# First attention of an eight-core transformer kernel: scores made twice, once with the keys on the partitions

## The edit

The first attention gets a class of its own; the other two attention stages keep the old code. The scores are made as before, but only to take their maxima. The maxima, negated and split in two bfloat16 parts, are turned by one transpose for each batch element. The scores are then made again, transposed (77 keys on the partitions), and a second, bfloat16 matmul on top of each adds the negated maximum into the same PSUM region. ScalarE takes the exponentials of two banks at a time straight from PSUM. The values are multiplied as before, and 16 more matmuls with a block of ones give the sums, in the place where each is needed; VectorE inverts and multiplies 128x128 values. The sums over rows, the subtraction, GpSimd's multiplication, the 16 transposes and their copies are gone from this stage.

```diff
+class TurnedAttention:
+    SC, ST, MISC, PV = (0, 1), (2, 3, 4, 5), 6, 7
+    GROUPS = HEADS // HPR
...
+        def scores(g, b, hf):
+            n = 2 * (g.n * T + b) + hf
...
+            wait(pe, s["max"], n)
+            for r in range(2):
+                p0 = (2 * hf + r) * ROWS
+                last = pe.matmul(k.bank(a.SC[r])[:, 0:HPR * S], a.qT[g.u][p0:p0 + ROWS, b * P:(b + 1) * P],
+                                 a.KM[g.u][p0:p0 + ROWS, b, :, :], start=True, stop=True)
+        def turn_max(g, b):
+            m = g.n * T + b
+            pe.wait_ge(s["nm"], 2 * (m + 1))
+            pe.transpose(misc.bitcast(BF16)[:, 0:P], a.nm[m % 2], k.ident_b[:]).then_inc(s["turned"], 4)
+        def scores_turned(g, b):
+            m = g.n * T + b
+            pe.wait_ge(s["mxT"], 2 * (m + 1))
+            wait(pe, s["exp"], 2 * m)
+            for j in range(HPR):
+                for r in range(a.GROUPS):
+                    p0 = r * ROWS
+                    pe.matmul(k.bank(a.ST[r])[0:S, j * P:(j + 1) * P], a.KM[g.u][p0:p0 + ROWS, b, j, :],
+                              a.qT[g.u][p0:p0 + ROWS, b * P:(b + 1) * P], start=(j == 0), stop=False, skip_group_check=True)
+                for r in range(a.GROUPS):
+                    p0 = r * ROWS
+                    last = pe.matmul(k.bank(a.ST[r])[0:S, j * P:(j + 1) * P], a.select[p0:p0 + ROWS, j, :],
+                                     a.mxT[m % 2][p0:p0 + ROWS, :], start=False, stop=True, skip_group_check=True)
+            last.then_inc(s["st"], 4)
+        def attend(g, b):
...
+            for j in range(HPR):
+                for r in range(a.GROUPS):
+                    last = pe.matmul(k.bank(a.PV)[r * ROWS:(r + 1) * ROWS, P:2 * P], a.ones[:, j, :],
+                                     a.pT[m % 2][:, r, j * P:(j + 1) * P], start=False, stop=(j == HPR - 1),
+                                     skip_group_check=True)
+        def body(g, has_prev, has_next):      # PE
+            for b in range(T):
+                scores_turned(g, b)
+                if b == 2 and has_prev:
+                    output(g.prev())
+                if more2:
+                    scores(*a.slot(g, b + 2), 0)
+                if more1:
...
+                    turn_max(*a.slot(g, b + 1))
+                if m > 0:
+                    attend(*a.slot(g, b - 1))
+                if more2:
+                    scores(*a.slot(g, b + 2), 1)
+                if b < 2 and has_next:
+                    (keys, values)[b](g.next())
+                elif b >= 2 and k.two_ahead(g):
+                    (turn_x, queries)[b - 2](g.next().next())
...
+        def exps(g, b, hf):                   # ACT
+            act.wait_ge(s["st"], 4 * (m + 1))
+            wait(act, s["pv"], m - 1)
+            act.activation(a.pT[m % 2][:, 2 * hf:2 * hf + 2, :], k.psum[0:S, a.ST[2 * hf]:a.ST[2 * hf] + 2, :],
+                           ACT.Exp).then_inc(s["exp"], 1)
+        def body(g, has_prev, has_next):
+            for b in range(T):
+                exps(g, b, 0)
+                if b + 1 < T or has_next:
+                    copy_max(*a.slot(g, b + 1))
+                exps(g, b, 1)
...
+        def maxima(g, b, hf):                 # DVE
+            dve.wait_ge(s["scores"], n + 1)
+            dve.tensor_reduce(out, src, AX, ALU.max).then_inc(s["max"], 1)
+        def negate(g, b):
+            dve.tensor_scalar(nm[:, :, 0:HPR], mx, -1.0, None, ALU.mult).then_inc(s["high"], 2)
+            dve.scalar_tensor_tensor(out=nm[:, :, HPR:2 * HPR], in0=mx, scalar=-1.0, in1=nm[:, :, 0:HPR],
+                                     op0=ALU.mult, op1=ALU.subtract).then_inc(s["nm"], 2)
+        def normalise(g, b):
+            dve.reciprocal(a.rden[m % 2], k.bank(a.PV)[:, P:2 * P]).then_inc(s["rden"], 2)
+            dve.tensor_tensor(a.attT[g.u][:, b * P:(b + 1) * P], k.bank(a.PV)[:, 0:P], a.rden[m % 2],
+                              ALU.mult).then_inc(s["aT"], 2)
...
-            attention.pe(pe, w0)
+            turned.pe(pe, w0)
```

More of the change, by code:

```diff
@@ L288, in __init__, with prepare @@
         w.bo = k.row(w.stage, p + "bo", P)
+    def prepare(w, k, dve):
+        k.weights_in(dve, w.stage)
+        dve.wait_ge(k.s_tanh, 1)
+        gate = k.tanh_g[:, w.layer:w.layer + 1]
+        dve.tensor_scalar(w.wo[:], w.wo[:], gate, None, ALU.mult).then_inc(k.s_prep, 1)
+        dve.tensor_scalar(w.bo[:], w.bo[:], gate, None, ALU.mult).then_inc(k.s_prep, 1)
+        dve.tensor_scalar(w.bq[:], w.bq[:], HD ** -0.5, None, ALU.mult).then_inc(k.s_prep, 1)
+        dve.wait_ge(k.s_prep, k.prepared(w.stage))
@@ new lines, with __init__, slot, sync @@
+class TurnedAttention:
+    SC, ST, MISC, PV = (0, 1), (2, 3, 4, 5), 6, 7
+    GROUPS = HEADS // HPR
+    def __init__(a, k, later):
+        a.k = k
+        k.fresh()
+        a.cT, a.xn, a.qT, a.kT = k.two(T * S), k.two(T, P), k.two(TILE), k.two(T, S)
+        a.xnT = k.cut(TILE)
+        a.KM = k.two(T, HPR, S)
+        a.va = k.two(T, HEADS, ROWS, parts=S)
+        a.ones = k.cut(HPR, ROWS, parts=S)
+        a.pT = k.two(a.GROUPS, HPR * P, parts=S)
+        a.mx, a.nm, a.mxT = k.two(HEADS), k.two(P, dt=BF16), k.two(P, dt=BF16)
+        a.rden, a.attT = k.two(P), k.two(TILE)
+        a.yt = k.cut(T, P)
+        a.select = k.weight("attn0", "shift_select", [P, HPR, S], BF16)
+        a.ctx_in = later.ctx_in
+        a.s = {n: later.s[n] for n in "xnT q_mm qT k_mm kT KM v_mm va scores max exp pv y_mm yt added".split()}
+        a.s.update({"ready": later.s["zeros"], "high": later.s["sub"], "nm": later.s["norm"], "turned": later.s["turned"],
+                    "mxT": later.s["den"], "st": later.s["pT"], "rden": later.s["rden"], "aT": later.s["biased"]})
+    def slot(a, g, b):
+        if b >= T:
+            return g.next(), b - T
+        if b < 0:
+            return g.prev(), b + T
+        return g, b
+    def sync(a, sp, w):
+        k, s = a.k, a.s
+        def load(g):
+            wait(sp, s["v_mm"], g.n - 1)
+            sp.dma_start(a.cT[g.u], k.A["ctx_T"][:, g.n * T * S:(g.n + 1) * T * S]).then_inc(a.ctx_in[g.u], 16)
+        def body(g, has_prev, has_next):
+            if has_next:
+                load(g.next())
+            if not has_prev:
+                for stage in k.ORDER[1:]:
+                    for tile, source in k.loads[stage]:
+                        sp.dma_start(tile, source).then_inc(k.s_w["later"], 16)
+        load(k.first(w.stage))
+        k.over_groups(w.stage, body)
+    def pe(a, pe, w):
+        k, s = a.k, a.s
+        misc, count = k.bank(a.MISC), k.groups(w.stage)
+        def turn_x(h):
+            k.ln_transpose(pe, h, h.n, a.xn, a.MISC)
+        def queries(h):
+            pe.wait_ge(s["xnT"], h.n + 1)
+            pe.matmul(misc, w.wq[:], a.xnT, start=True, stop=True).then_inc(s["q_mm"], 1)
+        def keys(h):
+            pe.wait_ge(a.ctx_in[h.u], 16 * (h.it + 1))
+            pe.matmul(misc[:, 0:T * S], w.wk[:], a.cT[h.u], start=True, stop=True).then_inc(s["k_mm"], 1)
+        def values(h):
+            for t in range(T):
+                last = pe.matmul(misc[0:S, t * P:(t + 1) * P], a.cT[h.u][:, t * S:(t + 1) * S], w.wv[:],
+                                 start=True, stop=True)
+            last.then_inc(s["v_mm"], 1)
+        def scores(g, b, hf):
+            n = 2 * (g.n * T + b) + hf
+            pe.wait_ge(s["qT"], g.n + 1)
+            pe.wait_ge(s["KM"], g.n * T + b + 1)
+            wait(pe, s["max"], n)
[3 more added lines that the diff above has]
+                                 a.KM[g.u][p0:p0 + ROWS, b, :, :], start=True, stop=True)
+            last.then_inc(s["scores"], 1)
+        def turn_max(g, b):
[17 more added lines that the diff above has]
+        def attend(g, b):
+            m = g.n * T + b
+            pe.wait_ge(s["va"], g.n + 1)
+            pe.wait_ge(s["exp"], 2 * m + 2)
+            wait(pe, s["aT"], 2 * m)
+            for j in range(HPR):
+                for r in range(a.GROUPS):
+                    pe.matmul(k.bank(a.PV)[r * ROWS:(r + 1) * ROWS, 0:P], a.va[g.u][:, b, r * HPR + j, :],
+                              a.pT[m % 2][:, r, j * P:(j + 1) * P], start=(j == 0), stop=(j == HPR - 1),
+                              skip_group_check=True)
+            for j in range(HPR):
+                for r in range(a.GROUPS):
+                    last = pe.matmul(k.bank(a.PV)[r * ROWS:(r + 1) * ROWS, P:2 * P], a.ones[:, j, :],
+                                     a.pT[m % 2][:, r, j * P:(j + 1) * P], start=False, stop=(j == HPR - 1),
+                                     skip_group_check=True)
+            last.then_inc(s["pv"], 1)
+        def output(g):
+            pe.wait_ge(s["aT"], 2 * (g.n + 1) * T)
+            for t in range(T):
+                last = pe.matmul(misc[:, t * P:(t + 1) * P], a.attT[g.u][:, t * P:(t + 1) * P], w.wo[:],
+                                 start=True, stop=True)
+            last.then_inc(s["y_mm"], 1)
+        def body(g, has_prev, has_next):
```

(220 more changed lines are left out.)

6 lines of the change are left out of this document (3 added, 3 removed).

## What the kernel has to compute

```python
# x (64, 128, 128), ctx_1024 (64, 77, 128): 16 heads of 8, 128 queries, 77 keys
x = x + jnp.tanh(g_xattn[0]) * _L0_xattn_ref(_layernorm(x, axis=-1), ctx_1024, ctx_1024, L0_xattn_Wq, ...)
# _L0_xattn_ref: per head h
#   scores = (q Wq + bq)_h (ctx Wk + bk)_h^T / sqrt(8)
#   probs  = softmax(scores over the 77 keys)
#   out    = concat_h(probs (ctx Wv + bv)_h) Wo + bo
x = x + jnp.tanh(g_ffn[0]) * _L0_ffn_ref(_layernorm(x, axis=-1), ...)
...   # six more stages
```

## The kernel as it stood

| what | value |
|---|---|
| profiled execution: its own time, its span | 2334.45 us, 2332.7 us (core 3) |
| spans of the eight cores | 2310.6 to 2332.7 us |
| mean granted TensorE clock, whole span | 0.876 to 0.893 |
| 40 to 505 us (all within `attn0`): PE, DVE, ACT, POOL busy | 434.29, 348.03, 246.57, 219.45 us of 465 |
| granted clock there; from 520 to 700, 700 to 900, 900 to 1300 us | 0.77; 0.95, 1.00, 0.98 |
| 160 to 400 us: records of the value matmuls (L424), 32 to a batch element | 1024, so 32 elements in 240 us |
| output bias add (L672), once a group | 16 times, first at 92.1, last at 526.0 us |
| full clock: key projection L381, values L385, output L435 (one group each) | 0.79, 1.04, 1.16 us |
| clock 0.5: query projection L377, turning x L245 (one group each) | 1.91, 1.12 us |
| ScalarE copy of 77x512 from PSUM (L496), mean | 588 ns |

### Its profile

The page is one execution under the profiler, slowest core; times in us unless marked ns, Lnnn a source line. Parts: engine busy times, 40 slices in busy tenths (PEclk is TensorE's granted clock), DMA queues, the critical chain, the costliest instruction groups (busy, mean ns, idle before and its releaser), DMA issues.

```text
span 2332.7 us, 41541 instructions; the slowest of 8 cores (2310.6 to 2332.7 us)
## 1 busy us (share of the span) xinstructions
PE 2065.7 (89%) x16260; PEld 1502.7 (64%) x16260; DVE 1645.8 (71%) x3985; ACT 1100.6 (47%) x1614; POOL 595.8 (26%) x626
## 2 busy tenths in 40 slices
PE   6999899997999999799999999999994586787699
PEld 3666566665777777577777777777773234564588
DVE  6777877756777767587777777777764777667644
ACT  3555555543333333356666666666661363323321
POOL 4444555430000000222223222232211205403200
PEclk9767888768999999899999999999996696585599
DMA  6000000000000000000000000000001000000100
GB/s 184 4 6 7 7 7 7 4 1 21 1 1 1 1 1 1 9 6 5 4 4 4 4 7 4 4 4 4 1 2 36 1 0 17 19 1 12 37 1 10
DMA packets 15230, 26.29 MB, mean 11 GB/s; under 512 B 4533, under 2 KB 10532, under 8 KB 14524
## 3 DMA queue, kind: packets, MB, share of 16 engines
q1 hardware_dynamic: 13508, 19.59, 2.8%
q10 hardware_dynamic: 1528, 4.04, 0.5%
HBM read 23.10 MB, written 0.52 MB: 10 GB/s over the span
## 4 chain that ended last, share of the span: by engine, by line
PE 57%; DVE 26%; ACT 8%; issue 5%; POOL 2%; DMA 1%; ACTq 0%; DVEq 0%; SPq 0%; POOLq 0%
PE psum L837 7%; PE psum L411 7%; PE psum L399 4%; PE psum L814 3%; PE psum L424 3%; PE psum L816 3%; PE psum L815 3%; PE psum L1248 3%; DVE sb_arena L1519 3%; PE psum L1964 2%; DVE sb_arena L663 2%; PE psum L829 2%; DVE sb_arena L1567 2%; PE psum L1182 2%; DVE sb_arena L657 2%
## 5 line engine op out<-in xcount | busy, mean ns | idle before, releaser
L411 PEld LDWEIGHTS psum<-sb_ident,sb_arena 128*77 128x77 f32 x1280 | 193.9, 192 | 141.6 <-POOL sb_arena L560 90.1
L411 PE MATMUL psum<-sb_ident,sb_arena 128*77 128x128 f32 x1280 | 242.1, 349 | 44.8 <-POOL sb_arena L560 44.2
L496 ACT ACTIVATE sb_arena<-psum 77x512 f32<-77x512 f32 x320 | 180.1, 588 | 155.6 <-PE psum L411 155.5
L560 POOL TENSOR_TENSOR sb_arena<-sb_arena 128x616 f32<-128x616 f32 x160 | 195.9, 1224 | 221.5 <-DVE sb_arena L666 220.5
L1450 POOL TENSOR_TENSOR sb_arena<-sb_arena 128x1024 f32<-128x1024 f32 x64 | 122.0, 1906 | 487.9 <-DVE sb_arena L1526 487.9
L888 ACT ACTIVATE sb_arena<-psum 128x512 f32<-128x512 f32 x160 | 95.5, 598 | 226.3 <-PE psum L816 224.5
L1519 DVE TENSOR_REDUCE sb_arena<-sb_arena 77x16 f32<-77x1024 f32 (+1 forms) x128 | 154.6, 1208 | 50.3 <-ACT sb_arena L1326 30.8
L1182 PE MATMUL psum<-sb_rounded 128*77 128x512 f32 (+1 forms) x384 | 181.8, 474 | 5.7 <-DVE sb_rounded L1512 3.9
L489 ACT ACTIVATE sb_arena<-sb_arena 128x616 f32<-128x616 f32 x160 | 114.3, 715 | 148.9 <-DVE sb_arena L657 94.5
L837 PE MATMUL psum<-sb_f_down,sb_arena 128*128 128x128 f32 x1280 | 183.3, 287 | 0.0
L1014 DVE TENSOR_TENSOR sb_arena<-sb_arena,psum 128x512 f32<-128x512 f32 x144 | 98.7, 686 | 115.4 <-PE psum L816 68.5
(11 more groups left out here) (256 smaller groups left out, 4413.0 us busy)
## 6 DMA issues: line engine op xcount, KB each, us to landing
sb_arena<-in_ctx_T_dram SPq DMA_DIRECT2D x20, 154.0 KB, 2.2
sb_arena<-in_ctx_tok_dram SPq DMA_DIRECT2D x16, 154.0 KB
sb_x<-in_x_dram ACTq DMA_DIRECT2D x2, 1216.0 KB, 20.1
sb_x_wide<-in_f_w_dram SPq DMA_DIRECT2D x1, 2048.0 KB, 8.4
sb_arena<-in_f_w_dram SPq DMA_DIRECT2D x4, 512.0 KB, 5.0
sb_x<-in_x_dram ACTq DMA_DIRECT2D x1, 1152.0 KB, 13.3
sb_f_down<-in_f_down_dram SPq DMA_DIRECT2D x1, 576.0 KB
sb_arena<-in_f_gate_dram SPq DMA_DIRECT2D x1, 576.0 KB, 3.9
```

The costliest lines, as they stand in the source:

```text
L411: last = pe.transpose(k.bank(a.PT[q])[0:S, h * P:(h + 1) * P], src[:, 4 * q + h, :], k.ident[:])
L496: act.activation(a.pT[n % 4][:, 4 * q:4 * q + 4, :].rearrange("s h p -> s (h p)"), k.bank(a.PT[q])[0:S, :], ACT.Copy).then_inc(s["pT"], 1)
L560: pool.tensor_tensor(out, out, a.rden[hf].unsqueeze(2).broadcast_to([P, HALF, S]), ALU.mult).then_inc(s["norm"], 1)
```

## On the chip

New time over old: 0.9625, so faster.

The kernel after takes 2286.88 us in the median of its runs (2241.7 to 2364.4), the one before 2339.86; in some executions one die runs slower, whatever the kernel, and such runs lie in that median but not in the ratio, which for the kernel after rests on 2241.7 and 2256.56 us. The ratio is 0.9625 (95% interval 0.9526 to 0.9724): 88 us less, about 2250 us. The profiled execution took 2241.7 us, its span is 2239.9 us on core 4.

A forecast was written before the change was run, and what follows sets the result against it. TensorE was to bound the first attention: 6.4 us an element, 6.75 with 5% for waits and clock losses, 432 us for the stage, 48 less. Predicted 2289 us, 8 times in 10 between 2250 and 2345; faster by over 1%: 0.68.

The forecast's parts named there:

- Two limits alternate before: the loop at full clock, TensorE at half clock: First attention before: VectorE/ScalarE loop 6.8 us an element at full clock, TensorE the limit at clock 0.50; mean clock 0.77.
- The loop is cut, and TensorE becomes the one limit: First attention after: VectorE about 3.3 us an element, ScalarE 3.0, exponentials hidden, TensorE the one limit without gaps.
- The clock should stay near 1.00: First attention after: TensorE without gaps keeps its clock near 1.00, as in the stage that follows.
- The rival: First attention: quarter-array matmuls and short waits leave clock 0.77, 8.3 us an element, kernel 2385 us; slower by over 1%: 0.16.
- TensorE's new work is 6.4 us an element, 6.75 with 5% for waits and clock losses: First attention after: TensorE work 6.4 us an element, 6.75 with 5% for waits and short clock losses; 432 us, 48 less.
- The old work: First attention before: TensorE's scores 1.58 us, transposes 2.20, values 1.08, projections and output 1.1; 6.0 us an element at full clock.
- Matmuls on four row groups overlap: Turned scores in first attention: 16 float32 matmuls on four row groups put at 1.1 us, 16 bfloat16 ones at 0.3.
- VectorE needs about 3.3 us an element, ScalarE 3.0: First attention after: VectorE's maxima, tiny operations and two of 128x128 about 3.3 us; ScalarE's two exponentials plus copies 3.0.

## Looking back

### Why the prediction was right, and where its size was off

The main cause of the 88 us (2339.9 us to about 2250): in the first attention, a loop through VectorE and ScalarE held TensorE back, to 6.9 us an element at full clock, and the gaps this left brought the granted clock down to 0.77 on average on the slowest core, so that an element took 7.5 us there. The change cuts the loop, TensorE works without long gaps at a granted clock of 1.00, and an element takes 6.1 us. The first feed-forward begins 89.2 us earlier, and the profiled run is 93 us shorter. About half of this is the clock and half the loop. With two useless matmuls more for each half of an element, the old kernel kept a clock of 1.00 and still took 6.9 us an element; its first feed-forward began 45.0 us earlier than before and 44.2 us later than after the change.

The forecast was 2289 us. The measured ratio of 0.9625 puts the kernel at about 2250 us, the lower end of the stated range. That the median of all its executions, 2286.88 us, stands beside the forecast is luck.

- *Two limits alternate before: the loop at full clock, TensorE at half clock.* Right. With one useless matmul more for each half, which fills TensorE's gaps, the old kernel became 37 us faster (ratio 0.9841), and its clock rose from 0.80 to 0.98 from 40 to 400 us. With two it gained 39 us. At full clock a group of four elements took 27.9 us without them, 27.5 with one and 27.5 with two, so that it is not TensorE's work that sets this time.
- *The loop is cut, and TensorE becomes the one limit.* Right in the main. With the sums and their wait alone left out of the old kernel, it gained 57 us (ratio 0.9754), and its cores that kept most of their clock finished at 2228 to 2231 us, level with the changed kernel. At full clock its group took 23.3 us against 24.45, so the new layout is not needed for the speed, though that kernel does not make the sums at all. What the new layout adds is evenness: in the old one the transposes still wait for GpSimd, the eight cores had clocks of 0.83 to 0.96 from 40 to 400 us, and the slowest took 2274 us. After the change all eight show 1.00 there. TensorE's lead as the limit is small, as the last point shows.
- *The clock should stay near 1.00.* Right: 1.00 from 40 to 400 us on every core. The rival, that many quarter-array matmuls leave the clock at 0.77 and the kernel at 2385 us (its own sum, 532 us for 480, gives 2389), did not come about. With each maximum taken three times, and TensorE's work unchanged, the changed kernel took 156 us more at clocks of 0.77 to 0.82: waiting, not the shape of the matmuls, takes the clock. The Trainium skill, page "TensorE: Matmul & The Clock Gate", section "Part 1: The HAM clock gate", says that the default state is throttled and that activity releases it. By that rule the traces agree: half clock follows stretches in which TensorE waited (busy 3.11 us of 5 before, 3.57 with the matmuls added, 3.06 with the maxima taken three times). The changed kernel has no such stretch (3.84 us of 5 at the least) and shows no half clock from 40 to 400 us.
- *TensorE's new work is 6.4 us an element, 6.75 with 5% for waits and clock losses.* The first number is the step that was off, and it nearly halved the forecast gain (48 us against 88). The blocks were summed by their durations, in which the drain of one overlaps the start of the next. By starts, turned scores and maxima took 1.20 us where 1.4 was put, scores 1.38 for 1.58, values 0.90 for 1.08, ones 0.99 for 1.0. Over a group of four elements TensorE was busy for 23.34 us, 5.8 an element instead of 6.4. The old work had been put too high in the same way: 6.0 us, where the old kernel without its sums was busy for 22.20 us a group, 5.6 an element. The increase was near the forecast, 0.3 us for 0.4. The 5% was about right as well: TensorE was idle for 1.1 us of the 24.45 of a group, all of it waits, as no clock was lost. The 0.64 us between 6.75 and 6.11, times 64, is 41 us, which closes the difference of 40.
- *Matmuls on four row groups overlap.* Right: a round of four float32 and four bfloat16 matmuls takes 0.29 to 0.30 us by starts, where a single float32 one of this width on the full array takes 0.27. The Trainium skill, page "TensorEngine Tiling (Array Packing)", section "Key Properties", has tiles load weights and multiply in parallel; the trace agrees with that 0.29 us.
- *VectorE needs about 3.3 us an element, ScalarE 3.0.* VectorE's was too low: it was busy 69.94 us of 100, 4.2 us an element, of which the reciprocal of 128x128 from PSUM takes 957 ns. ScalarE's was too high, at 41.79 us of 100 or 2.5. Neither cost anything, as TensorE needs 6.1. But VectorE bounds what comes next: with the 16 matmuls by ones left out, 0.99 us each time, only 38 us of 63 were gained, with TensorE waiting for the maxima and the clock at 0.93 to 0.98.

What stays open: why, in the old layout without sums, some cores held the clock and others not, with waits of the same number and length.

### What to carry to other kernels

An engine with a busy share of 90% and more can still be the victim: look at its clock beside its busy time in short windows, and find what made it wait just before the clock fell. To learn whether the clock is at stake, give TensorE harmless matmuls in its gaps; if the kernel gets faster with more work, it was. To learn what limits it at full clock, compare one round of the loop with and without them: a time that does not change (27.5 us a group here, with one or two) is not TensorE's. And sum pipelined blocks from start to start, not by durations, when a forecast rests on them.

### What the runs showed of the hardware

- Two matmuls of 0.27 us put into a 6.9 us element of the old kernel made it 37 us faster. In that run a stretch with gaps of 1.4 us in 5 (3.57 busy) was followed by some 14 us at half clock. With the sums left out, one wait of 1.10 us was followed by blocks of almost double length (1.98 us for 1.10).
- A reciprocal of 128x128 float32 from PSUM took 957 ns on VectorE, the multiplication of the same size with one operand from PSUM 292 ns, the reciprocal of 128x8 203 ns.
- Exponentials of 77x1024 in two PSUM banks took 1.02 us in one instruction, 13% less than twice the 0.59 us of a 77x512 copy.
- The same program on eight cores can run one stage at clocks of 1.00 and of 0.76 on two cores of one die (cores 4 and 6 from 200 to 300 us, with the sums left out of the old kernel).
- Three kernels with TensorE busy for 23.42, 25.62 and 26.70 us a group at full clock took 27.87, 27.53 and 27.51 us for it.
